# Two graph layers on one core: eight panel products ahead of the first flip, beta added at the hand-over, x loaded first

## The diff under test

It has these parts. In step one (index 0) eight spreads instead of four stand ahead of the first flip, and later pairs get fewer; the uses of spreads are handed out by a list of their own. The threshold search of step one starts from a range of 2^11 instead of 2^15, has one fine pass fewer, and one flag instead of two kinds of loss; a lost row there goes to the search over whole rows at once. ScalarE's lifts of step one stand ahead of other tasks, and a steer next to the following lift. beta is added to x1 once by VectorE ahead of the second layer, instead of by 16 adds of GpSimd at the end. x's first two parts are loaded ahead of W; the attention columns, W1's transpose and the first products with We are put elsewhere in the order.

```diff
+FIRST_RANGE = 11.0
+FIRST_RATIO = [2.0 ** (FIRST_RANGE / 2 ** (k + 1)) for k in range(STEPS)]
+FIRST_END = 2.0 ** -FIRST_RANGE
-FINE = (8, 8)
+FINE = (7, 8)
...
-TURNED = 4
-SIDE_FIRST = (4, 4)
-SIDES = ((2, 2, 2, 2, 2, 1, 1, 0), (2, 1, 2, 1, 2, 2, 2, 0))
+TURNED = 8
+SIDE_FIRST = (8, 4)
+USES = (3, 2, 2, 2, 2, 2, 2, 1)
+SIDES = ((2, 1, 1, 1, 1, 1, 1, 0), (2, 1, 2, 1, 2, 2, 2, 0))
...
-LIFTS_BEFORE = ({"mix": 1, "turn_mix": 1, "spread": 1, "use_mix": 1}, {"mix": 1, "odd_mix": 2, "second": 3})
+LIFTS_BEFORE = ({"spread": 1, "mix": 1, "odd_mix": 1, "turn_mix": 1, "odd_use_mix": 1}, {"mix": 1, "odd_mix": 2, "second": 3})
...
-            delayed = [("use_spread", t) for t in summed]
+            SUMMED.append(turned[:USES[a // 2]])
+            delayed, turned = [("use_spread", t) for t in SUMMED[-1]], turned[USES[a // 2]:] + [t for _, t in now]
...
-        name = "odd_" + kind if step and kind == "mix" and t % 2 else kind
+        name = "odd_" + kind if "mix" in kind and t % 2 else kind
...
+                if lifts and lifts[0][0] == "steer":
+                    tasks.append(lifts.pop(0))
                 if lifts:
                     tasks.append(lifts.pop(0))
-                    if lifts and lifts[0][0] == "steer":
-                        tasks.append(lifts.pop(0))
...
+            sp.dma_start(Xb[:, 0:QT, :], rows(x)[:, 0:QT, :]).then_inc(x_in[0], 16)
+            sp.dma_start(Xb[:, QT:2 * QT, :], rows(x)[:, QT:2 * QT, :]).then_inc(x_in[1], 16)
             sp.dma_start(We[:, :, 0:D], rows(W)).then_inc(w0_in, 16)
...
-            sp.wait_ge(x1_set, NT)
+            sp.wait_ge(xb_set, 1)
             sp.dma_start(x1_dram, Xb[:].rearrange("p t d -> p (t d)")).then_inc(x1_out, 16)
...
-                if m == len(y_parts) - 2:
-                    pool.wait_ge(x1_in, 48)
-                    for i in range(NT):
-                        part = x1r[:, i * D:(i + 1) * D]
-                        nc.gpsimd.tensor_tensor(out=part, in0=part, in1=bet, op=ALU.add).then_inc(xb_set, 1)
...
+                if n == 1:
+                    attention_columns()
...
+            dve.wait_ge(beta_in, 16)
+            dve.wait_ge(h_set, 2 * NT)
+            with_beta = bet.rearrange("p (o d) -> p o d", o=1).to_broadcast([P, NT, D])
+            nc.vector.tensor_tensor(out=Xb[:], in0=Xb[:], in1=with_beta, op=ALU.add).then_inc(xb_set, 1)
...
-                        start, factor = Zs, LOW_END * RATIO[0]
+                        start, factor = Zs, FIRST_END * FIRST_RATIO[0]
...
                         with dve.If(any_lost > 0):
...
-                            if step:
-
-                                dve.wait_ge(vec_done, max(junk_free))
-                                whole_rows(i)
-                            else:
-                                bisect(i, FINE[step], lambda t: junk2[:, t % 2, :], lambda t: cand[:, t % 2, :])
-                                take(i, eighth)
-                                with dve.If(any_lost > 1):
-
-                                    dve.wait_ge(vec_done, max(junk_free))
-                                    whole_rows(i)
+                            dve.wait_ge(vec_done, max(junk_free))
+                            whole_rows(i)
```

More of the change, by code:

```diff
@@ L91, in order_of_step @@
     first, side = side[:SIDE_FIRST[step]], side[SIDE_FIRST[step]:]
-    summed = [t for _, t in first]
+    turned = [t for _, t in first]
     first = staggered(first) if step == 0 else first
@@ L118, in order_of_step @@
                 body = staggered(now[:1] + mixes + now[1:])
-                tasks += body[:2] + delayed[:2] + body[2:4] + delayed[2:] + body[4:]
+                if len(now) > 1:
+                    tasks += body[:2] + delayed[:2] + body[2:4] + delayed[2:] + body[4:]
+                else:
+                    tasks += body[:5] + delayed[:1] + body[5:7] + delayed[1:] + body[7:]
             if a == NT - 4:
                 tasks += [("next_gk", q) for q in range(NQ - 1)]
-            SUMMED.append(summed)
-            summed = [t for _, t in now]
         else:
             tasks += now[:1] + mixes + now[1:]
-    assert not side
+    assert not side and (step or not turned)
     return tasks
@@ L358, in build @@
         gam = arena[:, 2 * QT * N + NT * D:2 * QT * N + NT * D + D]
-        bet = arena[:, 2 * QT * N + NT * D + D:2 * QT * N + NT * D + 2 * D]
+        bet = mbuf[:, 0:D]
         nth, aim, above, signs, rest, nlift0, nlift1, side_of = off1, off2, deno, rden, sm, sm2, rsum, csum
@@ L388, in build @@
         w2_in = sem("w2_in")
+        columns_set = sem("columns_set")
         w1t_full, w1t_set, w12_full, w12_set = map(sem, "w1t_full w1t_set w12_full w12_set".split())
@@ L411, in build @@
         means_set, top_mean_set = sem("means_set"), sem("top_mean_set")
-        xb_set = sem("xb_set")
+        xb_set, beta_in = sem("xb_set"), sem("beta_in")
         out_set = sem("out_set")
@@ L452, in _ @@
                              a.rearrange("d o -> o d").to_broadcast([P, D])).then_inc(w0_in, 16)
-            for i in range(NQ):
+            for i in range(2, NQ):
                 part = slice(i * QT, (i + 1) * QT)
@@ L466, in load_quarter @@
                                  adj[QT * c + i]).then_inc(quarter_in[c % 2], 16)
+            sp.dma_start(bet, beta.rearrange("(o d) -> o d", o=1).to_broadcast([P, D])).then_inc(beta_in, 16)
             load_quarter(0)
@@ L489, in _ @@
             sp.dma_start(gam, gamma.rearrange("(o d) -> o d", o=1).to_broadcast([P, D])).then_inc(x1_in, 16)
-            sp.dma_start(bet, beta.rearrange("(o d) -> o d", o=1).to_broadcast([P, D])).then_inc(x1_in, 16)
             sp.dma_start(x1r, x1_dram).then_inc(x1_in, 16)
@@ L593, in w12 @@
                 copy(W12[:, :, 1, :], parts).then_inc(w12_set, 1)
-            w1_turned()
             for n in range(NQ):
@@ L599, in _ @@
                     normalise(t, n)
-                if n:
-                    for q in (2 * n - 2, 2 * n - 1):
-                        flipped(TR_H + q, q)
-                else:
-                    w12()
-            for q in (2 * NQ - 2, 2 * NQ - 1):
-                flipped(TR_H + q, q)
+                if n == NQ - 1:
+                    w1_turned()
+                for q in (2 * n, 2 * n + 1):
+                    flipped(TR_H + q, q)
+            w12()
             def rows_of(c):
@@ L728, in _ @@
                             done.on(copy(aim[:, two], Zs[:, two], 2 * P_NUC))
-                            moved = done.on(copy(nth[:, two], Zs[:, two], -LOW_END * RATIO[0]))
+                            moved = done.on(copy(nth[:, two], Zs[:, two], -FIRST_END * FIRST_RATIO[0]))
                         if kind == "lift":
@@ L742, in _ @@
                             k = task[2]
-                            up = RATIO[k + 1]
-                            down = up / RATIO[k]
+                            up = FIRST_RATIO[k + 1]
+                            down = up / FIRST_RATIO[k]
                             if step == 0:
@@ L906, in h2_rows @@
                 n = PR_H2 + t
+                if t == 0:
+                    pe.wait_ge(columns_set, 2 * KD)
                 pe.wait_ge(tr_free, TR_H + t // 2 + 1)
@@ L912, in h2_rows @@
                 last.then_inc(pr_full, 1)
[L914 to L917, removed]
             for c in range(NQ):
@@ L920, in _ @@
                     flip_rows(TR_H, 0, q)
-                if c == 0:
+                if c == NQ - 1:
                     pe.wait_ge(w1t_set, 1)
@@ L926, in _ @@
                     last.then_inc(w12_full, 1)
[L927 to L931, removed]
+                for t in range(*LN_PARTS[c]):
+                    h2_rows(t)
+                if c == 1:
+                    pe.wait_ge(w2_in, 32)
+                    for i in range(KD):
+                        last = nc.tensor.transpose(pr[0:DA, 0, i * P:(i + 1) * P], W1s[:, i, :], ident[:])
+                    last.then_inc(w1t_full, 1)
             pe.wait_ge(pr_free, PR_H2 + NT)
@@ L1128, in scales, with attention_columns @@
                                                    in1=rstd[:, part], op0=ALU.mult, op1=ALU.mult).then_inc(norm_set, 1)
[L1131 to L1136, removed]
             for i, by in enumerate((1 - ALPHA, -(1 - ALPHA), -1.0, -ALPHA)):
                 filled = done.on(nc.vector.memset(shifts[:, i:i + 1], by))
+            def attention_columns():
+                dve.wait_ge(w0_in, 48)
+                for i in range(2):
+                    for c in range(KD):
+                        if i or c:
+                            dve.wait_ge(columns_set, 2 * i + c)
+                        nc.vector.scalar_tensor_tensor(out=wjunk, in0=We[:, c, 0:D], scalar=1.0, in1=albc[:, i, :],
+                                                       op0=ALU.mult, op1=ALU.mult,
+                                                       accum_out=We[:, c, D + i:D + i + 1]).then_inc(columns_set, 1)
             def h2_copy(t):
@@ L1154, in _ @@
                     variances(n)
```

(47 more changed lines are left out.)

## The computation

```python
# x [2048, 256], adj [2048, 2048]
h = relu(layernorm(x))
# layer 0: attention with row and column terms, weighted by adj
hw = h @ W
a  = leaky_relu(hw @ attn_l + (hw @ attn_r).T, 0.2)
nomi = exp(a - rowmax(a)) * adj
x1 = x + elu(nomi / (rowsum(nomi) + 1e-9) @ hw)
# layer 1
X = relu(layernorm(x1))
S = adj + eye
Rf = S / rowsum(S);  Rb = S / colsum(S)[:, None]
Xf = Xb = Xa = X;  Z = 0
for s in range(2):
    logits = (Xa @ W1) @ W2 @ (Xa @ W3).T
    # per row: softmax; keep the largest until 90% of the mass, softmax again
    A = softmax(where(nucleus_0.9(logits), logits, -inf))
    Xf = Rf @ Xf;  Xb = Rb @ Xb;  Xa = A @ Xa
    Z = Z + Xf @ U1[s] + Xb @ U2[s] + Xa @ U3[s]
out = x1 + layernorm(X + Z) * gamma + beta
```

## The kernel as it stood

| what | value |
|---|---|
| median of 3 runs | 1098.2 us (1096.31 to 1099.26) |
| profiled execution | 1096.63 us, span 1094.8 us |
| TensorE busy | 974.6 us, 89% |
| VectorE busy | 900.9 us, 82% |
| ScalarE busy | 652.4 us, 60% |
| GpSimd busy | 148.0 us, 14% |
| chain that ended last | PE 52%, DVE 22%, ACT 20%, issue 4% |

### Its profile

One profiled execution on the slowest core, in us unless ns is written; L12 is line 12 of the kernel. 1 busy time (PEld: TensorE's weight loads), 2 busy tenths in 40 slices (PEclk: granted clock), 3 DMA queues, 4 the chain that ended last, 5 costly groups with the idle time before them and its releaser, 6 DMA issues.

```text
span 1094.8 us, 12772 instructions
## 1 busy us (share of the span) xinstructions
PE 974.6 (89%) x3847; PEld 650.5 (59%) x3847; DVE 900.9 (82%) x2841; ACT 652.4 (60%) x1356; POOL 148.0 (14%) x157
## 2 busy tenths in 40 slices
PE   2999999971999999999979999899979998999993
PEld 1877786651666767666657654346455564656662
DVE  4699996398897988989899207999999899998968
ACT  3555797263676876868572323927595867759220
POOL 0000000110122111111200001110220211122205
PEclk9899999995999999999989989899998998999997
DMA  8303321120110112021101001210111110111122
GB/s 311 158 1 154 154 78 77 51 104 0 39 40 39 39 40 78 1 78 39 39 1 39 1 1 39 77 39 40 39 38 39 40 39 1 39 39 40 39 87 77
DMA packets 14856, 62.14 MB, mean 57 GB/s; under 512 B 1984, under 2 KB 8384, under 8 KB 8384
## 3 DMA queue, kind: packets, MB, share of 16 engines
q1 hardware_dynamic: 14784, 61.30, 15.1%
HBM read 57.10 MB, written 4.19 MB: 56 GB/s over the span
## 4 chain that ended last, share of the span: by engine, by line
PE 52%; DVE 22%; ACT 20%; issue 4%; SPq 1%; DMA 1%; DVEq 0%; ACTq 0%
PE banks L968 31%; PE banks L1084 7%; ACT lifted L737 5%; ACT lifted L734 4%; PE banks L989 4%; DVE mbuf L1321 4%; PE banks L1003 3%; DVE arena L1198 3%; ACT arena L561 3%; PE banks L958 3%; DVE arena L1202 2%; DVE arena L1407 2%; DVE nmax L1293 2%; DVE mbuf L1401 1%; ACT arena L824 1%
## 5 line engine op out<-in xcount | busy, mean ns | idle before, releaser
L968 PE MATMUL banks<-arena 128*128 128x256 f32 (+1 forms) x1024 | 355.9, 499 | 9.9 <-ACT arena L561 5.1
L968 PEld LDWEIGHTS banks<-arena 128*128 128x128 f32 x1024 | 192.8, 195 | 129.8 <-issue 115.8
L968 PE MATMUL banks<-Xn,arena 128*128 128x256 f32 (+1 forms) x1024 | 239.5, 382 | 0.7 <-ACT arena L561 0.7
L968 PEld LDWEIGHTS banks<-Xn,arena 128*128 128x128 f32 x1024 | 188.2, 190 | 38.4 <-issue 14.3
L561 ACT ACTIVATE arena<-banks 128x512 f32<-128x512 f32 (+3 forms) x206 | 104.6, 529 | 138.1 <-PE banks L989 87.4
L546 POOL TENSOR_TENSOR Xb<-Xb,arena 128x256 f32<-128x256 f32 x96 | 93.1, 970 | 568.9 <-ACT arena L561 478.1
L1293 DVE TENSOR_REDUCE nmax<-banks 128x1 f32<-128x2048 f32 x32 | 73.0, 2280 | 88.1 <-PE banks L1003 88.1
L824 ACT ACTIVATE arena<-banks,nmax 128x2048 f32<-128x2048 f32 x32 | 62.9, 1966 | 118.0 <-DVE nmax L1293 118.0
L1321 DVE SCALAR_TENSOR_TENSOR mbuf<-arena,th 128x2048 uint8<-128x2048 f32 x56 | 131.8, 2390 | 0.9
L1020 PE MATMUL banks<-arena 128*128 128x257 f32 x512 | 116.8, 388 | 7.4 <-DVE arena L1202 7.4
L1407 DVE MAX8 arena<-mbuf 128x8 f32<-128x64 f32 (+1 forms) x768 | 120.6, 232 | 2.2
(11 more groups left out here) (180 smaller groups left out, 1041.3 us busy)
## 6 DMA issues: line engine op xcount, KB each, us to landing
arena<-in_adj SPq DMA_DIRECT2D x48, 1024.0 KB, 4.9
Xb<-in_x SPq DMA_DIRECT2D x4, 512.0 KB, 8.4
x_scratch<-Xb SPq DMA_DIRECT2D x1, 2048.0 KB, 6.3
arena<-x_scratch SPq DMA_DIRECT2D x1, 2048.0 KB, 9.5
out<-Xb SPq DMA_DIRECT2D x2, 896.0 KB, 4.1
U12s<-in_L_gnn_U SPq DMA_DIRECT2D x4, 256.0 KB, 10.4
U3s<-in_L_gnn_U SPq DMA_DIRECT2D x2, 256.0 KB, 9.1
arena<-in_L_gnn_W SPq DMA_DIRECT2D x1, 256.0 KB, 2.7
```

Source lines behind the costliest of these rows:

```text
L968: last = nc.tensor.matmul(pr[:, n % 2, 0:width], panel[:, j * P:(j + 1) * P], right[:, j, 0:width], start=j == 0, stop=j == NT - 1)
```

## Timing with the edit

Run time went down by 1.6%.

The changed kernel takes 1081.03 us (median of 4 runs, 1076.51 to 1082.88) against 1098.73 us for the kernel before beside it (4 runs): a ratio of 0.9837, 95% interval 0.9803 to 0.9871. It is 17.7 us faster, about half of what was forecast, and outside the range of 1046 to 1077.

What follows compares the result with a forecast made beforehand. It took step one as bound by turns until the first pair, then by TensorE at 48.5 us a pair, VectorE and lifts next. Step one 26, tail 6.5, beta add 4.5, start 4: about 37 us, so 1061 us, range 1046 to 1077.

Steps and rivals of the forecast that it cites:

- the gap: Second layer, step one, before the first pair is filtered: TensorE idle 28 to 30 us; four panel products, about 31 us, fit.
- 43.5 to 45 us a pair: Step one's later pairs, each losing one panel product: down from about 48.5 us, with VectorE's work and waits counted.
- 18 us for four pairs: Step one: four later pairs lose one panel product each and gain about 4.5 us apiece, 18 us.
- the next limit: Step one's pairs after TensorE: VectorE, about 41.4 us of work a pair before savings, and ScalarE's lifts.
- VectorE's saving by the fine pass: Step one's threshold search: one fine pass of two rows and its small operations go, 1.7 us a pair.
- The other pairs: Step one: two pairs with one product before gain about 3 us each, the first pair about 2 us.
- The tail: End of the kernel: without GpSimd's beta adds some fourteen VectorE operations run at full pace, about 6.5 us gained.
- Beta's add on VectorE: Ahead of step one: the add, about 4.5 us, falls where VectorE waits for the first logits.
- The start: Start of the kernel: x no longer lands behind W's transfer, 6.34 us in the chain; about 4 us gained.
- The rival on the data: Step one's search loses a row; whole-row search adds some 100 us, about 1,165 us; slower given 0.04.

## Afterwards

### Why the prediction was wrong

- **What the profile had shown was right about the gap.** The forecast said that TensorE stood still for about 28 us ahead of the first pair's keep, at a clock of 0.50, and that four panel products of 7.15 us would fit. They did: in the changed kernel TensorE is busy 61.24 of 61.60 us there.

- **The step that failed: "43.5 to 45 us a pair", 18 us for four pairs.** The forecast took VectorE's busy time, 39.7 us after its saving, added some 4 to 5 us for waits without a row that shows them, and called it the next limit. The main cause of the small gain is that the next limit was a dependency that goes once round per pair, not an engine's work: keep on VectorE (2.8 us), flips and product on TensorE up to the next logits (14.8 us), then maximum, collection, search and flag on VectorE (32.0 us), 49.6 us together. Pairs measured 49.7 us after and 48.55 us before. Taking a product out of the pair makes TensorE wait for the keep (22.8 us in step one), and shortens nothing on that way round.

- **The way round also grew.** With the move undone its pieces measure 2.35 us for the keep, 12.0 for the flips and the product up to the logits, and 30.8 for VectorE, together 45.1 us against the 48.4 us that TensorE's products made of the pair; so by an estimate from that trace the move could have given 3.3 us a pair. With the move in, the same pieces average 2.5, 14.2 and 32.5 us. TensorE's grew as it ran at a low clock behind its wait, VectorE's as small operations fell beside GpSimd's adds (both below).

- **What the other kernels measured.** With the move undone alone the kernel took 1076.9 us, against 1081.0 with it. With the move kept, and nothing changed but the flips placed in the product's second half, the part on TensorE fell from 14.8 to 11.6 us, the pair to 46.7 us and the kernel to 1066.1 us. With those flips and the move undone it took 1077.8 us.

- **The idle time even cost something, which the forecast had not priced.** After a wait of 5.9 us TensorE ran 6 us at a granted clock of 0.54, four transposes in 1.12 us instead of 0.45, inside the very stretch that everything waits for. From the flips to the end of the logits the four pairs took 13.6 to 14.8 us, against 12.0 us in the kernel before. That, and VectorE's loss below, make the pair longer than before, though it holds less work. No run takes the clock or that loss away alone, so how the extra time divides between them is read from the traces and not shown by an experiment.

- **TensorE works in order.** The product that hosts the flips has them from its second panel on, so fourteen of its sixteen panels stand behind a wait for the keep that they do not need. The Trainium skill, page "PSUM — Partial Sum Buffer", section "Engine vs sequencer instructions", says that matmuls start and complete in program order; the trace agrees, with two panels done and then 5.9 us of nothing until the keep.

- **VectorE's saving by the fine pass, forecast at 1.7 us a pair, was there, and the move took it back.** From the woven logits to the next keep VectorE took 32.2 to 32.6 us before, 30.7 to 31.0 with the move undone, and 31.9 to 33.2 in the changed kernel; it was busy 42.4, 41.2 and 43.4 us a pair. In the changed kernel GpSimd's adds to Xb (two of them from 396.88 to 398.60 us) fall beside small operations of the search, and two of these take 0.56 and 0.57 us where their median is 0.16:

```profile
397.26 0.56 DVE L1349 TENSOR_TENSOR cs<-Ms,Ts 128x2 f32<-128x2 f32 x1
397.85 0.17 DVE L1356 TENSOR_SCALAR fs<-cs 128x2 f32<-128x2 f32 x1
398.06 0.57 DVE L1361 TENSOR_TENSOR th<-th,fs 128x2 f32<-128x2 f32 x1
```

- **The other pairs were over-priced.** The forecast had 3 us for each of two pairs that had one product before, and 2 us for the first pair. Step one gained 0.7 us in all instead of 26, and 4.6 us with the move undone.

- **The tail was right.** The forecast gave 6.5 us for beta's adds leaving GpSimd; the tail fell by 7.0 us, and with beta's adds put back on GpSimd the kernel took 1087.8 us, 6.8 us more. VectorE's operations take 0.94 us beside GpSimd's adds and 0.47 us alone. The Trainium skill, page "Trainium Architecture — The Big Picture", section "What this means for kernel authors", calls the port pair of the two engines an exclusive lock; the trace agrees in that either engine can hold the other up: an add of GpSimd's that takes 0.73 us alone took 4.28 us while VectorE's operations beside it kept their 0.47 us.

- **Beta's add on VectorE was free, as forecast.** It took 4.43 us from 182.91 us on, in a wait that was 11.7 us long before.

- **The start was mis-sized.** The forecast gave 4 us for x no longer landing behind W; the first logits came 7.9 us earlier. The first products with We begin at 13.19 us in the chain, before at 27.35, since they are now woven with the normalisation and not only with its later parts; the forecast had priced the transfer alone. The two were not tried apart. With the old start put back the kernel took 1086.6 us, 5.6 us more.

- **The rival on the data did not come in.** No search over whole rows ran: the trace has no instruction of its loop, and a pair holding one would have been some 100 us longer, where no two keeps that follow each other lie more than 55 us apart.

### What to carry to other kernels

Before moving work off the busiest engine, follow the dependency that goes once round per iteration (here keep, flips, logits, maximum, search, keep) and add up its pieces: the move can gain no more than the difference (here 48.4 less 45.1 us), whatever the shares of busy time say. And that only if the pieces keep their length: an engine that now stands still may run slower behind its wait, as TensorE did here. Where an in-order engine must wait for that chain, put work that doesn't need it ahead of the wait, so that what follows is short and the clock stays up; here the move was then worth 11.7 us (1077.8 against 1066.1). Where GpSimd's adds run beside VectorE's last operations, see whether they can be done earlier; here that gave 7 us.

### What the runs showed of the hardware

- A GpSimd add of 128x256, 0.73 us alone, took 4.28 us at the end of the changed kernel, beside back-to-back operations of VectorE, and ended as those ended; the chain has it as the wait ahead of the last two tiles:

```profile
1068.33 4.31 POOLq L237
1072.64 0.02 issue
1072.66 0.43 DVE st L1103
```

  In the kernel before, it was VectorE that took twice its time while GpSimd ran sixteen adds in a row. Which of the two loses has not been tried here.

- A pause of TensorE of 5.9 us was followed by a granted clock of 0.54 for 6 us, and the flips and logits behind it took 14.8 us instead of 11.8. With the longest pause cut to 2.9 us the mean over the pairs was 0.98 instead of 0.95.
